# Moving the next head's weight product between the score steps of the current head

**Profiler page.** One profiled execution on the slowest core, in us unless ns is written; L12 is line 12 of the kernel. 1 busy time (PEld: TensorE's weight loads), 2 busy tenths in 40 slices (PEclk: granted clock), 3 DMA queues, 4 the chain that ended last, 5 costly groups with the idle time before them and its releaser, 6 DMA issues.

```text
span 3295.2 us, 59177 instructions; the slowest of 8 cores (3286.6 to 3295.2 us)
## 1 busy us (share of the span) xinstructions
PE 3043.7 (92%) x21141; PEld 1636.6 (50%) x21456; DVE 1636.5 (50%) x3869; ACT 1154.4 (35%) x2137; POOL 342.5 (10%) x473
## 2 busy tenths in 40 slices
PE   5786799999999999999999999999999999988887
PEld 3552354545454545454545454545454545454553
DVE  4677546353535453545444444545353535254575
ACT  2563232333242323332423242324232323241461
POOL 3204301010101010101010101010101010002201
PEclk9998899999999999999999999999999999999999
DMA  7736753343335242515261517060707070407616
GB/s 164 116 72 162 159 87 51 66 65 55 60 57 77 44 67 50 84 36 78 39 95 25 90 27 109 11 101 16 119 1 114 3 118 1 74 26 202 116 28 217
DMA packets 125225, 253.88 MB, mean 77 GB/s; under 512 B 16528, under 2 KB 35600, under 8 KB 124944
## 3 DMA queue, kind: packets, MB, share of 16 engines
q0 software_dynamic: 109616, 205.55, 37.9%
q1 hardware_dynamic: 15328, 44.54, 3.9%
HBM read 396.85 MB, written 25.17 MB: 128 GB/s over the span
## 4 chain that ended last, share of the span: by engine, by line
PE 86%; DVE 5%; issue 4%; DMA 2%; ACT 2%; POOL 0%; SPq 0%; DVEq 0%; ACTq 0%; POOLq 0%
PE psF L915 27%; PE psF L881 27%; PE psF L861 13%; PE psT L838 4%; PE psF L720 3%; PE psO L821 2%; PE psO L634 2%; PE psF L694 2%; PE psF L899 2%; DVE X L1096 2%; DMA xc<-x 1%; PE psF L608 1%; PE psF L767 1%; DMA xc<-xs 1%; PE psF L661 1%
## 5 line engine op out<-in xcount | busy, mean ns | idle before, releaser
L915 PE MATMUL psF<-ln_fm,Q_sb 128*128 128x512 bf16 (+3 forms) x4968 | 983.0, 346 | 26.6 <-ACT P_sb L1398 17.5
L881 PE MATMUL psF<-ln_fm,M_sb 128*128 128x512 bf16 x4001 | 880.5, 379 | 5.0
L915 PEld LDWEIGHTS psF<-ln_fm,Q_sb 128*128 128x128 bf16 x5120 | 464.7, 98 | 432.1 <-issue 35.5
L881 PEld LDWEIGHTS psF<-ln_fm,M_sb 128*128 128x128 bf16 x4096 | 400.5, 98 | 481.6
L1380 ACT ACTIVATE Q_sb<-psF,u_sb 128x512 bf16<-128x512 f32 x512 | 351.7, 687 | 733.8 <-PE psF L881 515.0
L1398 ACT ACTIVATE P_sb<-psF,nmx 128x1024 bf16<-128x1024 f32 (+7 forms) x384 | 329.8, 862 | 420.7 <-DVE nmx L1238 364.3
L861 PE MATMUL psF<-wk_sb,wq_sb 128*128 128x512 bf16 x2000 | 444.6, 380 | 4.1 <-ACT ln_fm L1274 1.4
L1223 DVE TENSOR_REDUCE mxv<-psF 128x1 f32<-128x512 f32 (+2 forms) x234 | 236.9, 1027 | 400.2 <-PE psF L915 399.6
L555 POOL DMA_DIRECT2D nat<-wkqv x256 | 136.1, 542 | 1977.6 <-DVE nat L1128 1975.5
L1357 ACT ACTIVATE PT_sb<-psT 128x1024 bf16<-128x1024 bf16 (+7 forms) x256 | 166.1, 649 | 426.1 <-PE psT L838 424.6
L861 PEld LDWEIGHTS psF<-wk_sb,wq_sb 128*128 128x128 bf16 x2048 | 197.0, 98 | 233.7 <-issue 4.1
(11 more groups left out here) (108 smaller groups left out, 2163.0 us busy)
## 6 DMA issues: line engine op xcount, KB each, us to landing
nat<-wkqv POOLq DMA_DIRECT2D x256, 256.0 KB, 6.8
wq_sb<-wqT POOLq DMA_DIRECT2D x15, 2048.0 KB, 19.9
wk_sb<-wkT POOLq DMA_DIRECT2D x15, 2048.0 KB, 31.0
X<-f POOLq DMA_DIRECT2D x12, 1024.0 KB, 17.3
X<-f POOLq DMA_DIRECT2D x4, 2048.0 KB, 21.1
f1x<-f POOLq DMA_DIRECT2D x4, 2048.0 KB, 22.0
bq_row<-bkqv POOLq DMA_DIRECT2D x16, 512.0 KB, 24.9
bk_row<-bkqv POOLq DMA_DIRECT2D x16, 512.0 KB, 5.5
```

What stands on the lines that cost most here:

```text
L881: i = e.matmul(bank(b), M_sb[:, 1024 * c + 128 * jb: 1024 * c + 128 * (jb + 1)], ln2_fm[:, 2048 * c + 512 * ts: 2048 * c + 512 * (ts + 1)] ...
L915: i = e.matmul(bank(b, kw), Q_sb[:, 2048 * c + 128 * qb: 2048 * c + 128 * (qb + 1)], ln2_fm[:, 2048 * c + 512 * i2: 2048 * c + 512 * i2 + kw],
```

**Starting point.**

| what | value |
|---|---|
| timed, median of 3 (range) | 3793.38 us (3773.91 to 3835.55) |
| profiled execution, its own time | 3296.73 us |
| its span, slowest core | 3295.2 us |
| granted TensorE clock, all cores | 0.979 to 0.982 |
| TensorE matmul busy | 3043.7 us, 92% of the span |
| VectorE busy | 1636.5 us, 50% |
| ScalarE busy | 1154.4 us, 35% |
| VectorE copies of the product `M` out of PSUM | 175.2 us, 256 of 688 ns |

**Computes.**

```python
x = x + 0.5 * ffn(layernorm(x))          # sparse feed-forward layer
x = x + attention(layernorm(x))          # the change is here
x = x + 0.5 * ffn(layernorm(x))
# attention: D = 1024, H = 16 heads, full-width keys and queries, values of 64
y = einsum('bnd,hde->bhne', x, Wkqv) + bkqv
k, q, v = y[..., :D], y[..., D:2*D], y[..., 2*D:]
A = softmax(mask(einsum('bhnd,bhmd->bhnm', q, k) / sqrt(D)))   # causal
out = einsum('bhnm,bhmd->bnhd', A, v).reshape(B, N, D) @ Wp + bp
```

**Change tried.** Head 0's weight product stays ahead of everything. Every later head's product is computed during the head before it: one bank (of 16) behind each of the 16 score steps, read out by VectorE behind that step's maxima. The last transposes and value products of a head move into the next head's `Q`. The query row sums of head h+1 are computed at the start of head h, and the key row sums of head h+2 one block behind every second score step of head h. The queue of GpSimd asks for a head's weights behind its query rows, ahead of its next key rows. The ring's table of uses follows the new order.

```diff
     for h in range(H):
-        for ib in range(8):
-            add("M", 8 * h + ib, 2)
-            if h > 0 and h % 2 == 0 and ib == 7:
+        for n in range(32):
+            add("Q", 32 * h + n, 1)
+            if h > 0 and h % 2 == 0 and n == 16:
                 add("A", h // 2 - 1, 2)
...
         for p in range(16):
-            k = 16 * h + p
-            add("S", k, banks_of(ORDER[p]))
+            add("S", 16 * h + p, banks_of(ORDER[p]))
+            if h + 1 < H:
+                add("M", 16 * (h + 1) + p, 1)
...
             for h in range(1, H):
-                head_weights(e, h)
                 e.wait_ge(v_nat, nn)
...
                 natural(0, h)
+                head_weights(e, h)
...
+            def weights_product(h, n):
+                ib, jh = n // 2, n % 2
+                b = take(FIRST["M", 16 * h + n])
+                for c in range(8):
+                    i = e.matmul(bank(b),
+                                 wq_sb[:, 1024 * c + 128 * ib: 1024 * c + 128 * (ib + 1)],
+                                 wk_sb[:, 1024 * c + 512 * jh: 1024 * c + 512 * (jh + 1)],
+                                 start=(c == 0), stop=(c == 7))
+                i.then_inc(p_m, 1)
...
             for h in range(H):
+                if h > 0:
+                    turn(16 * h - 2, 0)
+                for n in range(32):
...
+                    if h > 0 and n == 3:
+                        turn(16 * h - 1, 0)
+                        turn(16 * h - 1, 1)
+                    if h > 0 and n == 5:
                         values(16 * h - 4)
+                    if h > 0 and n == 9:
                         values(16 * h - 2)
...
                             for x in turned_behind(k, i2):
                                 turn(k - 2, x)
+                    if h + 1 < H:
+                        if p == 0:
+                            e.wait_ge(s_wqk, 32 * (h + 3))
+                        weights_product(h + 1, p)
...
             for h in range(H):
+                if h > 0:
+                    turned(16 * h - 1)
+                    outputs(16 * h - 4)
+                    outputs(16 * h - 2)
...
+                if h + 1 < H:
+                    query_bias(h + 1)
...
                     if p >= 5 and p % 2 == 1:
                         outputs(k - 5)
+                    if h + 1 < H:
+                        weights_copied(h + 1, p)
+                    if p % 2 == 0 and h + 2 < H:
+
+                        e.wait_ge(v_wc, h // 2 + 1)
+                        key_bias(h + 2, [p // 2])
```

More of the change, by code:

```diff
@@ L55, in add @@
         uses.extend((kind, i, j) for j in range(n))
+    for n in range(16):
+        add("M", n, 1)
     for h in range(H):
-        for ib in range(8):
-            add("M", 8 * h + ib, 2)
-            if h > 0 and h % 2 == 0 and ib == 7:
+        for n in range(32):
+            add("Q", 32 * h + n, 1)
+            if h > 0 and h % 2 == 0 and n == 16:
                 add("A", h // 2 - 1, 2)
-        add("Q", h, 32)
         if h % 2 == 0:
@@ L779, in ring_release @@
             if kind == "M":
-                return v_m, 2 * i + j + 1
+                return v_m, i + 1
             if kind == "Q":
-                return a_q, 32 * i + j + 1
+                return a_q, i + 1
             if kind == "V":
@@ L854, in attn_pe @@
             e.wait_ge(a_lt, 16)
-            for h in range(H):
[L856 to L869, removed]
+            def weights_product(h, n):
[7 more added lines that the diff above has]
+                i.then_inc(p_m, 1)
@@ new lines, in attn_pe @@
+            e.wait_ge(s_wqk, 64)
+            for n in range(16):
+                weights_product(0, n)
+            for h in range(H):
+                if h > 0:
+                    turn(16 * h - 2, 0)
+                for n in range(32):
+                    ts, jb = n // 8, n % 8
+                    if ts == 0:
+                        e.wait_ge(v_m, 16 * h + (15 if jb < 4 else 16))
+                    b = take(FIRST["Q", 32 * h + n])
+                    for c in range(8):
+                        i = e.matmul(bank(b),
+                                     M_sb[:, 1024 * c + 128 * jb: 1024 * c + 128 * (jb + 1)],
+                                     ln2_fm[:, 2048 * c + 512 * ts: 2048 * c + 512 * (ts + 1)],
+                                     start=(c == 0), stop=(c == 7))
+                    i.then_inc(p_q, 1)
+                    if h > 0 and n == 3:
+                        turn(16 * h - 1, 0)
+                        turn(16 * h - 1, 1)
+                    if h > 0 and n == 5:
@@ L870, in attn_pe @@
                         values(16 * h - 4)
-                    if h > 0 and ib == 4:
+                    if h > 0 and n == 9:
                         values(16 * h - 2)
-                    if h > 0 and h % 2 == 0 and ib == 7:
+                    if h > 0 and h % 2 == 0 and n == 16:
                         turn_outputs(h // 2 - 1)
[L875 to L885, removed]
@@ L1135, in query_bias, with key_bias @@
                 natural(bq_row, u_sb[:, 8 * (h % 2): 8 * (h % 2) + 8], blocks)
-            def key_bias(h):
+            def key_bias(h, blocks=range(8)):
                 e.wait_ge(s_bk, 16 * (h + 1))
-                natural(bk_row, w_sb[:, 8 * (h % 2): 8 * (h % 2) + 8])
+                natural(bk_row, w_sb[:, 8 * (h % 2): 8 * (h % 2) + 8], blocks)
             def outputs(k):
@@ L1166, in turned, with weights_copied @@
                 e.tensor_copy(PT_sb[k % 4][:, 0: 1024], psT[:, 1024: 2048]).then_inc(v_tp, 1)
-            for h in range(H):
[L1169 to L1192, removed]
+            def weights_copied(h, n):
+                ib, jh = n // 2, n % 2
+                e.wait_ge(p_m, 16 * h + n + 1)
+                e.tensor_copy(M_sb[:, 1024 * ib + 512 * jh: 1024 * ib + 512 * (jh + 1)],
+                              bank(FIRST["M", 16 * h + n] % 6)).then_inc(v_m, 1)
+            for n in range(16):
+                weights_copied(0, n)
+                if n % 2 == 1:
+                    query_bias(0, [n // 2])
+            w = vstep(e.memset(ones[:], 1.0))
+            e.wait_ge(s_row, 48)
+            e.wait_ge(v_own, w)
+            e.scalar_tensor_tensor(bqT_sb[:], bqT_sb[:], 1.0 / 32.0, bkT_sb[:],
+                                   ALU.mult, ALU.mult).then_inc(v_c, 1)
+            key_bias(0)
+            key_bias(1)
+            for h in range(H):
+                if h > 0:
+                    turned(16 * h - 1)
+                    outputs(16 * h - 4)
+                    outputs(16 * h - 2)
                 if h % 2 == 0:
@@ L1371, in attn_act @@
                     turned(16 * h - 2)
-                    turned(16 * h - 1)
-                    if h % 2 == 0:
-                        turned_outputs(h // 2 - 1)
                 e.wait_ge(v_nat, 8 if h == 0 else 16 * h + 16)
@@ L1381, in attn_act @@
                         Q_sb[:, 2048 * jb + 512 * ts: 2048 * jb + 512 * (ts + 1)],
-                        bank((FIRST["Q", h] + n) % 6), AF.Identity,
+                        bank(FIRST["Q", 32 * h + n] % 6), AF.Identity,
                         bias=u_sb[:, 8 * (h % 2) + jb: 8 * (h % 2) + jb + 1],
                         scale=1.0 / 32.0).then_inc(a_q, 1)
+                    if h > 0 and n == 3:
+                        turned(16 * h - 1)
+                    if h > 0 and h % 2 == 0 and n == 16:
+                        turned_outputs(h // 2 - 1)
                 for p in range(16):
```

**Forecast.** The prediction took TensorE to bound the stretch: about 24 us of its waits go, 4 us is given back, net about 20 us, so 3793 - 20 = 3773 us, range 3705 to 3850.

**After the run.** The edit hardly moved the run time (-0.43%).

| | kernel before | changed kernel |
|---|---|---|
| time, median | 3299.72 us (21 runs, lowest 3295.07) | 3282.81 us (21 runs, lowest 3280.06) |
| ratio to before, 95% interval | | 0.9957 [0.9942, 0.9971] |
| profiled execution, its own time | 3296.73 us | 3307.64 us |
| span of core 0 in it, granted clock | 3292.6 us, 0.981 | 3277.0 us, 0.980 |

The change saves 17 us by the medians and 0.43%, about 14 us, by the ratio. The three timed runs of the kernel before that stood ahead of the prediction (3773.91 to 3835.55 us) have no clock on record, but they are as long as the slow runs that either kernel shows now and then (the changed kernel took 3668.72, 3816.26 and 3833.42 us with the cores of one die at a granted clock of 0.80 to 0.86 and the other die near 0.98), and the ratio leaves such runs out.

What follows compares the result with a forecast made beforehand.

Steps and rivals of the forecast that it cites:

- The level: Whole kernel: the time before was taken as 3793 us, with timed runs 15% longer than the profiled one.
- The gain: TensorE's waits in the score steps and at the head's end: about 24 us of idle time can go.
- the wait between the two pieces of the last step's transposes: Last score step of each head: the 1.10 us wait through one buffer stays, about 16 us in all.
- 0.50 us wait at the head's end: Head's end: this wait would be covered by the bank product added to every score step, about 1.7 us.
- The single wait at head 1: Head 1 may wait once for its weights; 4 us given back for this and VectorE's added work together.
- VectorE's added work: Score steps: 16 bank copies and eight row sums of 1.2 us, within the 4 us given back.
- The way to slower: Query product: late weights or row sums blocking VectorE lose 5 to 8 us per head, about 3870 us; slower 0.12.

**Why the prediction was right in the difference and wrong in the time.**

The changed kernel takes 3282.81 us against 3299.72 us, ratio 0.9957 [0.9942, 0.9971]. The main cause: TensorE is the bound, and a bank (one of 16 pieces) of the next head's weights product between two score steps fills the time in which it waited for the softmax chain. Its waits on the exponentials fall from 16.5 to 1.3 us, and the stretch of 14 heads between the first score products of head 1 and head 15 is 28.3 us shorter on the core that is read, 28.3 to 33.4 us on all eight. One wait of 15.7 us for the weights of head 1 gives about half of it back.

- **The level.** The prediction took 3793 us, the only timed median it had, and subtracted 20 us from it; the profiled execution beside it had taken 3296.73 us. Repeated runs of the same unchanged kernel have a median of 3299.72 us, so the profiled execution was the usual one and the three timed runs the exception. The step that failed is the choice of base: a gap of 15% between the timed and the profiled execution was left unexplained and yet kept as certain. The difference that was forecast, 20 us faster, is close to the 14 to 17 us measured, but by luck in part: a gain and a cost were both put too small, and the two errors nearly cancel, as told next.

- **The gain was under-sized.** It was put at 24 us, the listed waits of TensorE less the one between the two pieces of the last step's transposes. With the weights product put back into one block behind the steps, and the rest of the change kept, the stretch of 14 heads is 2269.17 us, against 2271.84 us before and 2238.37 us with the banks between the steps and head 1's weights early: the interleaving is worth 31 us there, and the whole change 33.5 us. TensorE's idle time in that stretch fell from 2271.84 - 2226.59 = 45.3 us to 22.7 us. The other 11 us are time that the profile counts as busy, for the same 14,673 matmuls. They are pipeline: a 512-column matmul is listed with 379 ns, whose end the profile models, but in an unbroken row 256 of them take 55.42 us, 216 ns each, so about 0.16 us of a break can lie hidden behind the listed end of the matmul before it. The Trainium skill states in "TensorE: Matmul & The Clock Gate", section "Part 2: What happens when you issue a matmul", that the drain of one matmul overlaps the fill of the next. The 379 and 216 ns agree with this. Taken from each start to the next in the two traces, the usual spacing of every shape adds up to 2206.5 us in both kernels, and what goes beyond it to 65.3 us before and 31.9 us after, in 145 and 72 breaks of more than 0.03 us. The 73 breaks that are gone hid 0.15 us each on average, which is the 11 us.

- **One wait stayed as forecast, another against it.** It was said that the wait between the two pieces of the last step's transposes would not go. It is 0.94 us at each head after the change, 1.1 us before, and with the 0.50 us wait at the head's end, which was to vanish and did not, it makes up the 21.6 us left. That 0.50 us wait lies inside the last score step, ahead of the new bank, where the bank cannot cover it. What went instead are 4.1 us of waits on ScalarE's copies of the transposes, which the forecast had left out.

- **The single wait at head 1 was mis-sized.** The prediction gave back 4 us for it and for VectorE's added work together. The wait alone is 15.7 us, and 17.2 us with the slow start behind it, where the granted clock was 0.56. With head 1's weights asked for ahead of its query rows, and its query row sums spread over the steps, the wait is gone and the lowest run falls from 3280.06 to 3262.06 us. What the prediction missed is that head 0 is not like the others: it has 24 row tiles to load and sum before head 1's query rows, so the weights are issued 51 us after its query product began, not some 22 us. Putting back the old fetch order for all heads, and nothing else, only moved the wait: 21.9 us at the value product, and a lowest run of 3282.04 us, not told apart from the changed kernel.

- **The way to slower did not come, narrowly.** It was that the weights, asked for late, would hold up every head. They were thought to land about 55 us into a later head's query product, 7 us early. In the head looked at they landed 58 us in, 3 us early, and nothing waited. VectorE's 16 copies and eight row sums within the steps cost little that TensorE's waits show: from 400 to 2880 us, and besides the transposes' copies, TensorE waited 1.2 us for VectorE's read-out of the value product, and 1.9 us there for something that the profile does not name.

**What to carry to other kernels.**

Where an engine is busy 98% of a stage, as here, independent work placed between dependent steps can recover the short waits and, with them, the part of each break that the list of waits does not show: 11 of 33.5 us here. Before moving a fetch behind another consumer, work out its issue time for the first iteration by itself: the prologue has its own queue of loads, and one wait there can eat the gain of half the iterations, as 17.2 of some 33 us did here. And when the timed and the profiled execution of one kernel differ by 15%, forecast a ratio, and treat the level as unknown.

**What the runs showed of the hardware that was not expected.**

- One wait of 15.7 us on TensorE left its granted clock at 0.56 for the next 3.6 us; eight matmuls took 3.24 us there and 1.73 us at 2.4 GHz. That stall cost about 1.5 us more than it lists. A wait of TensorE of 1.9 us in head 2's value product on the same core was followed by a granted clock of 0.66 from 782 to 787 us, and there sixteen 512-column matmuls took 4.92 us instead of 3.45 us: again 1.5 us.
- Row tiles of 256 KB land in 6.3 us as a median on core 0, but of the five issued around head 1's two weight loads, four of them behind the loads in the same queue, the median was 30.3 us. The Trainium skill states in "DMA: Bandwidth & Descriptors", section "Two DMAs through the same engine are not ordered", that within one queue of a DMA engine descriptors start in order; the trace agrees: the weights landed at 461 us, and the four tiles issued behind them from 437.74 us on only after that. Row tiles queued so are what stopped VectorE for 17.4 us at head 0 when the weights product was one block: a late load of a side computation can hold up the chain through an engine that does its work in order.
